# Attention over 8192 keys: both weighted sums of a cycle issued ahead of its key and value projections

**Trace summary.** One profiled execution on the slowest core, in us unless ns is written; L12 is line 12 of the kernel. 1 busy time (PEld: TensorE's weight loads), 2 busy tenths in 40 slices (PEclk: granted clock), 3 DMA queues, 4 the chain that ended last, 5 costly groups with the idle time before them and its releaser, 6 DMA issues. The chain is left out here.

```text
span 2032.8 us, 53835 instructions
## 1 busy us (share of the span) xinstructions
PE 1895.7 (93%) x23292; PEld 1284.3 (63%) x23292; DVE 1225.6 (60%) x1806; ACT 1313.0 (65%) x1603; POOL 1167.3 (57%) x576
## 2 busy tenths in 40 slices
PE   6869999999999999999999999999999978778998
PEld 3437777777776777677767777767666644454444
DVE  5896667666666666666667666766521136556443
ACT  4647776777777777777777777777778806654441
POOL 3437777777767676767676767676888820120000
PEclk9999999999999999999999999999999999887999
DMA  6300000000000000000000000000022000004310
GB/s 209 117 5 2 6 6 2 2 6 5 2 6 5 2 2 6 6 2 2 6 6 2 2 6 2 2 2 2 2 64 86 17 2 21 1 1 151 119 62 21
DMA packets 32149, 49.45 MB, mean 24 GB/s; under 512 B 2728, under 2 KB 18216, under 8 KB 31920
## 3 DMA queue, kind: packets, MB, share of 16 engines
q1 hardware_dynamic: 31920, 46.06, 7.0%
HBM read 43.96 MB, written 1.05 MB: 22 GB/s over the span
## 5 line engine op out<-in xcount | busy, mean ns | idle before, releaser
L299 POOL TENSOR_TENSOR pl<-p,ph 128x1024 f16<-128x1024 f32 x512 | 1084.5, 2140 | 426.2 <-ACT ph L535 426.2
L601 DVE TENSOR_REDUCE cmx<-slot 128x2 f32<-128x1024 f32 x512 | 623.7, 1224 | 316.9 <-PE slot L342 316.9
L528 ACT ACTIVATE p<-slot 128x1024 f32<-128x1024 f32 x512 | 496.4, 1021 | 327.7 <-PE slot L358 327.7
L535 ACT ACTIVATE ph<-p 128x1024 f16<-128x1024 f32 x512 | 510.9, 1050 | 0.0
L383 PE MATMUL pv<-vt,ph 128*128 128x129 f16 x3072 | 373.7, 220 | 3.9 <-POOL pl L299 2.7
L385 PE MATMUL pv<-vt,pl 128*128 128x65 f16 x3072 | 366.9, 193 | 0.0
L331 PE MATMUL slot<-w_hl,store 128*128 128x128 f16 x4608 | 299.4, 219 | 9.1 <-ACT p L528 9.0
L331 PEld LDWEIGHTS slot<-w_hl,store 128*128 128x128 f16 x4608 | 275.7, 98 | 32.8 <-ACT p L528 27.8
L383 PEld LDWEIGHTS pv<-vt,ph 128*128 128x128 f16 x3072 | 280.5, 97 | 5.1 <-POOL pl L299 4.3
L385 PEld LDWEIGHTS pv<-vt,pl 128*128 128x128 f16 x3072 | 278.4, 98 | 0.0
L319 PE MATMUL slot<-store,w_hl 128*128 128x256 f16 x1962 | 252.2, 274 | 8.2
(11 more groups left out here) (187 smaller groups left out, 2121.0 us busy)
## 6 DMA issues: line engine op xcount, KB each, us to landing
store<-in_ctxT SPq DMA_DIRECT2D x32, 384.0 KB, 3.4
store<-in_L_ffn_w_in SPq DMA_DIRECT2D x8, 1024.0 KB, 7.6
store<-in_L_ffn_w_out SPq DMA_DIRECT2D x8, 1024.0 KB, 5.6
store<-in_L_xattn_Wo SPq DMA_DIRECT2D x1, 2048.0 KB, 9.2
w_raw<-in_wk_pairs SPq DMA_DIRECT2D x8, 192.0 KB, 2.3
w_raw<-in_wv_pairs SPq DMA_DIRECT2D x8, 192.0 KB, 2.4
p<-in_x SPq DMA_DIRECT2D x1, 1024.0 KB, 6.0
k_high<-in_L_xattn_Wq SPq DMA_DIRECT2D x1, 1024.0 KB, 9.6
```

The lines of the kernel that those rows point to most:

```text
L299: nc.gpsimd.tensor_tensor(PL[:, k % P_RING], p32[:, k % P32_RING], ph[:, k % P_RING], ALU.subtract).then_inc(pl_ready, 1)
L528: nc.scalar.activation(p32[:, k % P32_RING], W[:].rearrange("p h n -> p (h n)"), ACT.Exp, scale=EXP_SCALE).then_inc(exp_done, 1)
L535: nc.scalar.activation(ph[:, k % P_RING], p32[:, k % P32_RING], ACT.Copy).then_inc(ph_ready, 1)
L601: nc.vector.tensor_reduce(cmx[:, p % 2, :, 2 * (b % 2) + unit % 2, b // 2], W[:], X_AXIS, ALU.max).then_inc(m_red, 1)
```

**Old kernel.**

| what | value |
|---|---|
| time, median of 3 runs | 2031.7 us (2030.87 to 2031.82) |
| profiled execution | 2034.62 us, span 2032.8 us |
| TensorE busy, whole span | 1895.7 us (93%) |
| TensorE busy from 400 to 1400 us | 98%, at a granted clock of 1.00 |
| VectorE, ScalarE, GpSimd busy, whole span | 60%, 65%, 57% |
| one exponential (ACT, line 528), one high half (ACT, line 535) | 1.02 us, 1.05 us |
| low half of a key block (DVE, line 574), start to end | 0.42 us |
| scores of one half block (lines 352 to 358), from the first start to the next stage | 0.86 us |

**Reference program.**

```python
x = x + cross_attention(layernorm(x), ctx, Wq, Wk, Wv, Wo, bo)   # this stage holds the change
x = x + self_attention(layernorm(x), Wq, Wk, Wv, Wo)
x = x + mixture_of_experts(layernorm(x), ...)
# cross attention: 512 queries, 8192 keys, 16 heads of 64, context of width 384
q, k, v = x @ Wq, ctx @ Wk, ctx @ Wv
attn = softmax(q k^T / sqrt(64)); out = (attn @ v) @ Wo + bo
```

**Patch.** In cycles 1 to 255, but for the second block of each pair, TensorE issues the weighted sums of the cycle before right after the second unit of maxima, and projects keys and values behind them. Keys and values go to the banks of slot SB rather than SA, and wait for the exponential of score block b; the row of maxima goes to SA. The waits for `k_lo` and `v_done` move from score block a to score block b. ScalarE takes the high half of the keys after both high halves of the probabilities. VectorE keeps its order and reads the other slot.

```diff
@@ TensorE, cycle(c)
+                        if c == 0:
+                            pe.wait_ge(m_red, unit)
+                        if has_r(c - 1):
+                            pe.wait_ge(mr_set, p + 2)
+                        pe.wait_ge(exp_done, max(2 * c - 1, 0))
+                        scores(c, 0, SA)
                         if has_k(c - 1):
                             pe.wait_ge(k_lo, c + K_AHEAD)
-                        if c == 0:
-                            pe.wait_ge(m_red, unit)
                         pe.wait_ge(v_done, c)
-                        scores(c, 0, SA)
-                        if has_r(c - 1):
-                            pe.wait_ge(mr_set, p + 2)
-                        pe.wait_ge(exp_done, 2 * c)
                         scores(c, 1, SB)
                     if has_m(c):
                         pe.wait_ge(m_red, unit + 1)
                         maxima(unit + 1, MAX)
+                    early = 1 <= c < BLOCKS and j != 1
+                    if early:
+                        weigh(2 * c - 2)
+                        weigh(2 * c - 1)
                     if has_v(c):
+                        pe.wait_ge(exp_done, 2 * c + 2)
+                        if has_k(c):
+                            project_keys(c + K_AHEAD, SB[:, 0])
+                        project_values(c, SB[:, 1])
+                    if has_r(c):
                         pe.wait_ge(exp_done, 2 * c + 1)
-                        if has_k(c):
-                            project_keys(c + K_AHEAD, SA[:, 0])
-                        project_values(c, SA[:, 1])
-                    if has_r(c):
-                        pe.wait_ge(exp_done, 2 * c + 2)
-                        max_row(p + 1, SB)
-                    if 1 <= c <= BLOCKS:
+                        max_row(p + 1, SA)
+                    if 1 <= c <= BLOCKS and not early:
                         weigh(2 * c - 2)
                         weigh(2 * c - 1)
@@ ScalarE, cycle(c)
-                    if has_k(c):
-                        keys_high(c + K_AHEAD, SA[:, 0])
                     probabilities_high(2 * c)
                     probabilities_high(2 * c + 1)
+                    if has_k(c):
+                        keys_high(c + K_AHEAD, SB[:, 0])
                     weights_high(c)
@@ VectorE, cycle(c)
                     if has_k(c):
-                        keys_low(c + K_AHEAD, SA[:, 0])
+                        keys_low(c + K_AHEAD, SB[:, 0])
                     if has_v(c):
-                        values(c, SA[:, 1])
-                    row_and_weights(c, SB)
+                        values(c, SB[:, 1])
+                    row_and_weights(c, SA)
```

**After the run.** The kernel now needs 4.0% more time.

The changed kernel takes 2114.5 us (median of 4 runs, 2110.14 to 2116.06) against 2031.8 us, a ratio of 1.040 with a 95% interval of 1.0385 to 1.0421. It is slower by 83 us; 2115 us had been forecast.

The account below looks back on a forecast made before the run. The prediction took VectorE's round trip, 6.10 us a cycle with the sums inside, as the bound; 2031.7 + 47 + 25 + 17 made about 2120 us, taken as 2115 for possible overlaps, with 2070 to 2145 for 8 in 10.

Parts of the forecast that it names:

- The last 35 cycles: Cycles without maxima: a chain across two cycles of 10.4 us, 5.2 a cycle against 4.69, was to cost +17 us.
- The ring through VectorE: Cycles with maxima: the sums enter VectorE's round trip, 6.10 us a cycle, 0.21 over the old period; +47 us over 220.
- The rare cycles: VectorE's once-in-32-cycles work enters the trip in full: about 4 us more for each of 7 pairs, +25 us.
- The step that missed: TensorE, cycles with maxima: the wait for block a's exponential ahead of the keys is removed, worth at most 48 us.
- faster case: If VectorE kept up, no trip exceeding TensorE's 5.67 us stream: 48 us gained, 1984 us; faster by over 0.2%, chance 0.08.
- late keys: Experiments' rival: ScalarE takes keys' high half last, delaying score block b, which sets the 6.02 us cycle; no chance given.

**Why the prediction was right in its time, and where a step missed.**

The change costs 83 us mainly because it puts the weighted sums, 1.43 us of TensorE's work in each cycle, into a ring with a reduction and two copies of VectorE. That ring had slack before and now sets the cycle, 6.02 us for 5.89 (28 us), and whatever VectorE does more in a rare cycle is paid in full (37 us, 6 of them at a lower granted clock). The last 35 cycles add 16 us by a chain of their own.

- **The ring through VectorE: shown, and the main cause.** The forecast was that the sums, put between the second maxima and the keys, enter a ring of first reduction, second maxima, sums, keys, values and value copies, 6.10 us long, where the cycle had been 5.89. The common cycle is 6.02 us and its trace shows that ring closed, with TensorE waiting for the reduction in 149 cycles where it waited in 16. An extra VectorE operation of 0.32 us lengthened it by 0.32 us and left the kernel before unchanged (1.0007 of its time); with half of the first reduction's columns left out, 0.54 us of VectorE's time, it fell to 5.84 us. The 0.08 us too many were the two value copies, taken as 0.88 us by their records and 0.80 from start to start. So this term was 28 us and not 47.
- **The rare cycles: right mechanism, larger in size.** That VectorE's once-in-32-cycles work enters the ring in full was forecast, with about 4 us more for each of 7 pairs of heads and 25 us in all (7 times 4 is 28); it was 37 us. Per full pair, the extra time over the common cycle rose from 3.1 to 7.7 us, 30 us over all pairs. Each of the two weight halves cost 0.77 us before and 1.89 us after, as VectorE's operation grew from 1.24 to 1.97 us by where it met GpSimd. The rest, 6 us that were not forecast, came in 4 pairs, where the distance with a weight half in it took 1.6 us more at a lower granted clock. The two errors, 19 us too much and 12 too little, nearly cancelled, and 5 us had been taken off for overlaps: the exact total is partly luck.
- **The last 35 cycles: right.** A chain of low half, sums, values, copies, score block b, exponential, high half and low halves, 5.2 us a cycle for 4.69, +17 us. Two cycles took 5.60 + 4.67 us, 5.13 each, and the cost was 16 us; with the old order put back there alone, the distances were 4.69 us again and the time 2102.1 us, 12 us lower.
- **The step that missed: the gain that was there to be had.** The prediction read 5.67 us as TensorE's own stream and 0.22 us of each cycle as the wait for the exponential of block a, worth up to 48 us. Half of that gap was no wait: a switch between matmuls over 64 and over 128 rows costs about 0.10 us, and a cycle has at least two of them in any order. The changed kernel with its first reduction halved, in which TensorE no longer waits for the reduction in the common cycle, still takes 5.84 us: 5.79 of its own stream and 0.05 of waiting for the value copies. So without the ring through the reduction the common cycle gains 0.05 us, about 11 us of 2032, and at most 0.10 us, an estimated 22 us; the forecast's faster case of 1984 us was out of reach. That kernel took 2071.2 us, as the rare and the last cycles cost more than was gained. The step didn't enter the forecast time, which was added up from the old cycle of 5.89 us.
- **The rival: late keys.** That ScalarE takes the keys' high half last and so delays score block b was the other reading. By it neither the length of the first reduction nor a spare VectorE operation behind the copies would matter; both did, by 0.18 and 0.32 us a cycle. Score block b does wait 0.05 us a cycle, but for the value copies, and ahead of these VectorE waits 0.17 us for TensorE's values, and not for the keys.
- **Undoing only the early sums is worse,** 2253.7 us with 6.80 us a cycle, as the keys and values in the slot of block b then wait about 1 us for its exponential. The parts of the change need each other, and their sum still loses.

**What to carry to other kernels.**

Before moving work into a gap on the busiest engine, follow each ring that passes the new place: an engine at 60% can become the limit when a hand-over it shares with the busiest one gets 1.5 us longer. Slack is where an engine idles ahead of one certain operation, not its share of busy time; a short spare operation put there in both kernels measures it. Take lengths from start to start, and look at what a gap is before counting it as gain.

**What the runs showed of the hardware.**

**Switching between row counts.** Each change between matmuls over 64 rows and over 128 rows cost TensorE about 0.10 us: 0.33 us from the last scores to the first sum where 0.22 us is the step. The Trainium skill, page "TensorEngine Tiling (Array Packing)", section "Key Properties", says that changing the tiling mode drains TensorE; the traces agree with a pause at each switch. Of two kernels in which the common cycle no longer waits for the reduction, the one with two switches a cycle (first reduction halved) took 5.84 us and the one with four (second maxima behind the sums) 6.05 us.

**VectorE behind GpSimd.** The weight half's operation took 0.54 us at the start of the kernel, ahead of GpSimd's first subtraction, 1.24 us before and 1.97 us after the change. Rounding 128x8 values took 0.17 us at the start, and behind a GpSimd subtraction 1.45 us before the change and 1.27 after. The weight half and the subtraction that it met, first before, then after:

```profile
410.57 2.14 POOL L299 TENSOR_TENSOR pl<-p,ph 128x1024 f16<-128x1024 f32 x1 [1.67 <-ACT ph L535]
...
411.89 1.24 DVE L560 SCALAR_TENSOR_TENSOR w_hl<-w_raw,w_hl 128x384 f16<-128x384 f32 x1 [0.83 <-ACT w_hl L483]
```

```profile
422.40 2.14 POOL L299 TENSOR_TENSOR pl<-p,ph 128x1024 f16<-128x1024 f32 x1
...
422.98 1.97 DVE L564 SCALAR_TENSOR_TENSOR w_hl<-w_raw,w_hl 128x384 f16<-128x384 f32 x1
```

Wherever it began, it ended 0.41 us after the subtraction, and so it did in the kernel with the spare operation (1.32 us long). The Trainium skill, page "SBUF — State Buffer", section "SBUF: two separate sides", calls the port pair of the two engines an exclusive lock, held for a whole instruction; these rows agree. In a ring without slack, such a wait is paid in full.

**The clock after a wait.** TensorE ran at 2.4 GHz (granted 1.00) through nearly all of the main stage. In 4 of 6 pairs it fell to 1.2 GHz shortly after a wait of 1.89 us behind a weight half. The windows of the changed kernel around one (start and end, length, busy times of PE, PEld, DVE, ACT, POOL, granted clock, DMA share, GB/s), and the wait:

```profile
672.00:678.00 6.00, 4.11 (x47) 2.51 (x45) 4.29 (x5) 4.60 (x8) 4.22 (x2) 1.00 0.03 5
678.00:680.00 2.00, 2.00 (x29) 1.77 (x30) 1.23 (x1) 1.04 (x2) 1.83 (x1) 0.65 0.28 90
680.00:682.00 2.00, 2.00 (x21) 1.63 (x19) 0.00 (x0) 0.00 (x0) 2.00 (x2) 0.50 0.00 0
682.00:684.00 2.00, 2.00 (x28) 1.58 (x28) 0.87 (x3) 0.38 (x1) 0.38 (x1) 1.00 0.00 0
```

```profile
677.98 0.39 PE L342 MATMUL slot<-k_high,queries_then_o 64*128 64x512 f16 x2 [1.89 <-DVE cmx L605]
```

The other weight half of each pair (7 times), with the same wait, saw no such fall, and in the kernel with the spare operation, where the wait behind a weight half was shorter, none did in these cycles. Why only some did was not settled.
